# Reordering loads, stores' waits and the weight transposes of a fused transformer block

### What is the reference?

```python
# x: (4, 2048, 512) f32, 16 heads of 32
x = x + attention(layernorm(x))          # q, k, v projections, softmax over 2048 keys, out @ Wo.T + bo
# scores = q k^T / sqrt(32), plus 0.1 where |i - j| <= 2
x = x + ffn(layernorm(x))
# ffn: rows of x and of the weight in blocks of 32, each scaled by max|block| / 7.5 and rounded
# to the fp6 (e2m3) grid, scaled back, then xd @ wd.T + bias
```

### What was edited?

It has four parts. In the last part of the kernel, the residual load of chunk c+3 in step c becomes that of chunk c+2. The eighteen first loads of keys and queries are issued three to a chunk, between the stores of chunks 5 to 10. The waits for the projections' last stores move from the end of `project` into the queue of the second stage, ahead of the loads that read those stores (the wait for the bias rows in the output is also put ahead of the first accumulating store). The FFN weights are turned and split in chunk 1 instead of chunk 0.

```diff
+            def load_first(i, r):
+
+                tile, parts, loaded, u = ((k_even, (k_hi_d, k_lo_d, k_hi_d), k_loaded, i) if i < QC else
+                                          (q_st, (q_hi_d, q_hi_d, q_lo_d), q_loaded, i - QC))
+                sp.dma_start(f32(tile[r * HD:(r + 1) * HD, u]),
+                             parts[r][u].rearrange("(h d) t -> d h t", d=HD)).then_inc(loaded[u], 16)
+
+            def chunk(c, more, first=False, second=False, last=False, beside=lambda n: None):
...
+                    beside(n)
...
-                if first:
+                if second:
                     sp.wait_ge(wd_lo_done, KB)
...
             chunk(0, True, True)
-            with sp.Fori(1, QC + 1) as c:
+            chunk(1, True, second=True)
+            with sp.Fori(2, QC + 1) as c:
                 chunk(c, True)
-            load_first()
-            with sp.Fori(QC + 1, NCH - 2) as c:
+            for s in part_out:
+                sp.wait_ge(s, 64 * QC)
+            sp.wait_ge(late_out, 64)
+            for i in range(QC + 2):
+                chunk(QC + 1 + i, True, beside=lambda n: load_first(i, n // 2 - 1) if n in (2, 4, 6) else None)
+            with sp.Fori(2 * QC + 3, NCH - 2) as c:
                 chunk(c, True)
             chunk(NCH - 2, False)
             store_xb(NCH - 1)
             chunk(NCH - 1, False, last=True)
-            sp.wait_ge(shift_loaded, 16)
-            sp.wait_ge(late_out, 64)
-            sp.wait_ge(xb_out, 16 * NCH)
-            sp.wait_ge(bias_out, 16 * NCH)
-            for s in part_out:
-                sp.wait_ge(s, 64 * NCH)
-            sp.wait_ge(v_out, 16 * NHG * NCH)
...
+                    if n >= 4 and second:
+                        fw_part(n - 4)
...
-                    if t == 3 and first:
-                        fw_parts()
...
+                    if 4 <= n < 4 + KB and second:
+                        act.wait_ge(wd_turned, n - 3)
+                        nc.scalar.activation(wd_hi[:, n - 4, :], ps_t[:, n - 4, :], ACT.Copy).then_inc(wd_hi_done, 1)
...
-                    for k in range(KB):
-                        act.wait_ge(wd_turned, k + 1)
-                        nc.scalar.activation(wd_hi[:, k, :], ps_t[:, k, :], ACT.Copy).then_inc(wd_hi_done, 1)
...
             for n in range(NP):
-                if n == 10:
+                products(0, n)
+            turn(1)
+            for n in range(NP):
+                if n == 3:
                     turn_weights()
-                products(0, n)
-            with pe.Fori(1, NCH - 3) as c:
+                products(1, n)
+            with pe.Fori(2, NCH - 3) as c:
...
+            sp.wait_ge(v_out, 16 * NHG * (NCH - 1))
             load_v(0, 0)
             load_v(0, 1)
+            for s in part_out:
+                sp.wait_ge(s, 64 * NCH)
             load_q(2)
             load_v(0, 2)
             load_v(0, 3)
+            sp.wait_ge(v_out, 16 * NHG * NCH)
+            sp.wait_ge(late_out, 64)
+            sp.wait_ge(xb_out, 16 * NCH)
+            sp.wait_ge(bias_out, 16 * NCH)
...
                 if c + 2 < NCH:
                     load_o(c + 2)
                     load_rec(c + 2)
-                if c + 3 < NCH:
-                    load_xb(c + 3)
+                if 1 <= c < NCH - 2:
+                    load_xb(c + 2)
...
+                if c == 0:
+                    pool.wait_ge(bias_out, 16 * NCH)
```

More of the change, by code:

```diff
@@ L93, in build @@
                   sem("ones_set"), sem("max_scored"), sem("max_taken"), sem("max_row"), sem("shift_loaded"))
-        project(nc, sem, ident, band_f, stream, x_ch, wq, wk, wv, wo, bq, bk, bv, bo, ocr_bias, ffn_w, ffn_b, out_ch,
+        stores = ([sem(f"part_out{i}") for i in range(4)], sem("v_out"), sem("late_out"), sem("xb_out"), sem("bias_out"))
+        project(nc, sem, ident, band_f, stream, stores, x_ch, wq, wk, wv, wo, bq, bk, bv, bo, ocr_bias, ffn_w, ffn_b, out_ch,
                 q_hi_d, q_lo_d, k_hi_d, k_lo_d, v_d, xb_d, wo_hi_d, wo_lo_d, wd_hi_d, wd_lo_d)
-        attend_and_finish(nc, sem, ident, band_f, stream, q_hi_d, q_lo_d, k_hi_d, k_lo_d, v_d, xb_d, wo_hi_d, wo_lo_d, wd_hi_d,
+        attend_and_finish(nc, sem, ident, band_f, stream, stores, q_hi_d, q_lo_d, k_hi_d, k_lo_d, v_d, xb_d, wo_hi_d, wo_lo_d, wd_hi_d,
                           wd_lo_d, o_d, sum_d, rec_d, out_ch)
@@ L121, with project @@
 LN_STEPS = TT + 6
-def project(nc, sem, ident, band_f, stream, x_ch, wq, wk, wv, wo, bq, bk, bv, bo, ocr_bias, ffn_w, ffn_b, out_ch,
+def project(nc, sem, ident, band_f, stream, stores, x_ch, wq, wk, wv, wo, bq, bk, bv, bo, ocr_bias, ffn_w, ffn_b, out_ch,
             q_hi_d, q_lo_d, k_hi_d, k_lo_d, v_d, xb_d, wo_hi_d, wo_lo_d, wd_hi_d, wd_lo_d):
     q_st, k_even, part_max, neg_max, shift, q_loaded, k_loaded, ones_set, max_scored, max_taken, max_row, shift_loaded = stream
+    part_out, v_out, late_out, xb_out, bias_out = stores
     x_loaded, b_loaded, w_hi_done, w_split = sem("x_loaded"), sem("b_loaded"), sem("w_hi_done"), sem("w_split")
@@ L138, in project @@
     proj_done, bank_free, part_hi = sem("proj_done"), sem("bank_free"), sem("part_hi")
[L139 to L142, removed]
+    bo_loaded, xb_ready = sem("bo_loaded"), sem("xb_ready")
     fw_loaded, fw_quant, wd_turned, wd_hi_done, wd_lo_done = (
         sem("fw_loaded"), sem("fw_quant"), sem("wd_turned"), sem("wd_hi_done"), sem("wd_lo_done"))
-    wo_loaded, wo_hi_done, wo_split, late_out = sem("wo_loaded"), sem("wo_hi_done"), sem("wo_split"), sem("late_out")
+    wo_loaded, wo_hi_done, wo_split = sem("wo_loaded"), sem("wo_hi_done"), sem("wo_split")
     NP = 3 * KB
@@ L243, in load_x @@
                 sp.dma_start(xin[:], x_ch[c]).then_inc(x_loaded, 16)
-            def load_first():
-                for s in part_out:
-                    sp.wait_ge(s, 64 * QC)
-                sp.wait_ge(late_out, 64)
[L250 to L259, removed]
+            def load_first(i, r):
[4 more added lines that the diff above has]
+            def chunk(c, more, first=False, second=False, last=False, beside=lambda n: None):
                 for n in range(2 * NHG):
@@ L347, in fw_scale_back, with fw_part @@
                                         ALU.mult).then_inc(fw_quant, 1)
-            def fw_parts():
-                for k in range(KB):
-                    v.wait_ge(wd_hi_done, k + 1)
-                    nc.vector.tensor_tensor(wd_lo[:, k, :], ps_t[:, k, :], f32(wd_hi[:, k, :]),
-                                            ALU.subtract).then_inc(wd_lo_done, 1)
+            def fw_part(k):
+                v.wait_ge(wd_hi_done, k + 1)
+                nc.vector.tensor_tensor(wd_lo[:, k, :], ps_t[:, k, :], f32(wd_hi[:, k, :]),
+                                        ALU.subtract).then_inc(wd_lo_done, 1)
             def take(c, n):
@@ L367, in take, with chunk @@
                         nc.vector.tensor_reduce(neg_max[:], part_max[:, 0], AX.X, ALU.max, negate=True).then_inc(max_row, 1)
-            def chunk(c, more, split_w=lambda n: None, first=False, take=lambda c, n: None):
+            def chunk(c, more, split_w=lambda n: None, first=False, second=False, take=lambda c, n: None):
                 split_w(0)
@@ L407, in _ @@
             chunk(0, True, split_w, True)
-            with v.Fori(1, NCH - 3) as c:
+            chunk(1, True, second=True)
+            with v.Fori(2, NCH - 3) as c:
                 chunk(c, True)
@@ L421, in split_w, with chunk @@
                 nc.scalar.activation(w_hi[:, n], w_raw[:, n], ACT.Copy).then_inc(w_hi_done, 1)
-            def chunk(c, more, split_w=lambda n: None, first=False):
+            def chunk(c, more, split_w=lambda n: None, first=False, second=False):
                 split_w(0)
@@ L450, in _ @@
             chunk(0, True, split_w, True)
-            with act.Fori(1, NCH - 1) as c:
+            chunk(1, True, second=True)
+            with act.Fori(2, NCH - 1) as c:
                 chunk(c, True)
@@ L526, in _, with attend_and_finish @@
                     ahead(c, n)
-def attend_and_finish(nc, sem, ident, band_f, stream, q_hi_d, q_lo_d, k_hi_d, k_lo_d, v_d, xb_d, wo_hi_d, wo_lo_d, wd_hi_d,
+def attend_and_finish(nc, sem, ident, band_f, stream, stores, q_hi_d, q_lo_d, k_hi_d, k_lo_d, v_d, xb_d, wo_hi_d, wo_lo_d, wd_hi_d,
                       wd_lo_d, o_d, sum_d, rec_d, out_ch):
```

### What does the profiler show before the change?

The page is one execution under the profiler, slowest core; times in us unless marked ns, Lnnn a source line. Parts: engine busy times, 40 slices in busy tenths (PEclk is TensorE's granted clock), DMA queues, the critical chain, the costliest instruction groups (busy, mean ns, idle before and its releaser), DMA issues.

```text
span 4354.2 us, 59922 instructions
## 1 busy us (share of the span) xinstructions
PE 4061.6 (93%) x21328; PEld 2558.6 (59%) x21328; DVE 3330.7 (76%) x5630; ACT 2409.8 (55%) x4651; POOL 3006.1 (69%) x1118
## 2 busy tenths in 40 slices
PE   7989989999999999999999999999999999767776
PEld 6868865555555555555555555555555555455555
DVE  5434568888888888888888888888888888455554
ACT  2212216667766676667667666666667766322221
POOL 2101108888888888888888888898998988423332
PEclk9999999999999999999999999999999999888888
DMA  7788758999999999999999999999999998734444
GB/s 264 234 245 238 233 153 176 191 199 198 195 204 186 209 186 203 197 192 204 190 208 186 210 190 197 198 196 204 185 211 191 202 199 188 183 105 115 114 115 83
DMA packets 292268, 825.14 MB, mean 190 GB/s; under 512 B 28832, under 2 KB 95392, under 8 KB 229536
## 3 DMA queue, kind: packets, MB, share of 16 engines
q0 software_dynamic: 72960, 486.57, 56.9%
q1 hardware_dynamic: 219040, 335.09, 27.7%
HBM read 211.82 MB, written 156.24 MB: 85 GB/s over the span
## 4 chain that ended last, share of the span: by engine, by line
PE 55%; DVE 14%; DMA 7%; ACT 3%; POOL 3%; issue 2%; SPq 1%; POOLq 0%; ACTq 0%
PE ps_a L859 19%; PE ps_a L845 19%; PE ps_b L824 16%; DVE part_max L1036 8%; DVE p_sb L1063 3%; DMA k_even<-rec_d 2%; ACT p_sb L1012 2%; DMA pair<-rec_d 2%; PE ps_b L870 1%; SPq L719 1%; DVE pair L1118 1%; POOL pair L1202 1%; DMA o_first<-o_d 1%; POOL o_first L1224 1%; POOL p_sb L1224 1%
## 5 line engine op out<-in xcount | busy, mean ns | idle before, releaser
L1036 DVE TENSOR_REDUCE part_max<-ps_b 128x1 f32<-128x512 f32 x4016 | 2464.1, 678 | 368.2 <-PE ps_b L824 368.0
L1202 POOL TENSOR_TENSOR pair<-p_sb 128x2048 f32<-128x2048 f32 x512 | 2455.9, 4817 | 67.0 <-ACT p_sb L1012 47.4
L1012 ACT ACTIVATE p_sb<-ps_a 128x512 f32<-128x512 f32 x4096 | 2084.0, 616 | 713.9 <-PE ps_a L845 709.9
L859 PE MATMUL ps_a<-p_sb,v_sb 128*32 128x512 f32 x8192 | 990.0, 600 | 34.3 <-DVE p_sb L1063 22.9
L845 PE MATMUL ps_a<-q_st,k_odd 97*128 97x512 f32 x2048 | 844.7, 415 | 18.4 <-ACT p_sb L1012 16.6
L845 PE MATMUL ps_a<-q_st,k_even 97*128 97x512 f32 x2048 | 844.4, 412 | 15.4 <-PEq L164 14.0
L824 PE MATMUL ps_b<-k_odd,q_st 96*128 96x512 f32 x2048 | 813.3, 397 | 0.0
L824 PE MATMUL ps_b<-k_even,q_st 96*128 96x512 f32 x1968 | 782.7, 398 | 0.0
L845 PEld LDWEIGHTS ps_a<-q_st,k_odd 97*128 97x128 f32 x2048 | 388.3, 190 | 342.8 <-issue 212.9
L845 PEld LDWEIGHTS ps_a<-q_st,k_even 97*128 97x128 f32 x2048 | 387.6, 189 | 330.7 <-issue 228.2
L859 PEld LDWEIGHTS ps_a<-p_sb,v_sb 128*32 128x32 f32 x8192 | 223.5, 109 | 517.0 <-ACT p_sb L1012 327.3
(11 more groups left out here) (111 smaller groups left out, 2870.2 us busy)
## 6 DMA issues: line engine op xcount, KB each, us to landing
pair<-pair POOLq DMA_DIRECT2D x448, 1024.0 KB, 8.9
q_st<-q_hi_d SPq DMA_DIRECT2D x128, 256.0 KB, 7.2
xin<-in_x SPq DMA_DIRECT2D x16, 1024.0 KB, 8.3
xb_d<-xb SPq DMA_DIRECT2D x16, 1024.0 KB, 5.3
q_hi_d<-s_hi SPq DMA_DIRECT2D x64, 256.0 KB, 6.2
q_lo_d<-s_lo SPq DMA_DIRECT2D x64, 256.0 KB, 7.2
k_hi_d<-s_hi SPq DMA_DIRECT2D x64, 256.0 KB, 2.6
k_lo_d<-s_lo SPq DMA_DIRECT2D x64, 256.0 KB, 3.2
```

Source lines behind the costliest of these rows:

```text
L859: last = nc.tensor.matmul(ps_a[h * HD:(h + 1) * HD, RING_S, :], v_sb[:, kt, h * HD:(h + 1) * HD], p_sb[:, s % SLOTS, h, :], start=(kt == 0 ...
L1012: nc.scalar.activation(p_sb[:, s % SLOTS, h, :], ps_s[:, (HG * s + h) % RING_S, :], ACT.Exp, scale=SCALE).then_inc(p_ready, 1)
L1036: nc.vector.tensor_reduce(part_max[:, unit % 2, col, n:n + 1], ps_m[:, max_place(unit, j) % RING_M, :], AX.X, ALU.max).then_inc(max_taken, 1)
L1202: nc.gpsimd.tensor_tensor(pair[:, m % PAIR_RING], p_sb[:, s % SLOTS], p_sb[:, (s + 1) % SLOTS], ALU.add).then_inc(paired, 1)
```

### How long did it take before?

| | before |
|---|---|
| median of three runs | 4355.88 us (4349.39 to 4359.87) |
| profiled execution, its own time | 4355.95 us |
| its span | 4354.2 us |
| TensorE (PE) busy | 4061.6 us, 93% |
| VectorE (DVE) busy | 3330.7 us, 76% |
| ScalarE (ACT) busy | 2409.8 us, 55% |
| GpSimd (POOL) busy | 3006.1 us, 69% |
| mean granted TensorE clock | 0.97 |
| DMA | 825.14 MB, mean 190 GB/s |

### Did it help?

Run time went down by 4.2%.

The changed kernel took 4170.22 us (median of four runs, 4166.14 to 4178.3), against 4356.91 us for the kernel before, measured beside it (4349.39 to 4359.87). The ratio is 0.9576, 95% interval 0.9556 to 0.9596: about 187 us less. The profiled execution has a span of 4176.5 us. It was the slowest of the four (4178.3 us), so the two traces stand 178 us apart and the medians 187.

What follows compares the result with a forecast made beforehand. The prediction took TensorE to bound the output chunks after the change, at 25 to 26.5 us a chunk. Its sum was 4356 - 144 - 12 - 9 - 6 = 4185 us, between 4150 and 4245.

Steps and rivals of the forecast that it cites:

- The main cause: Output chunks: SyncE's residual load of chunk c+3 waits for chunk c's last sums, holding the output and reciprocal loads behind it.
- How the wait reached the end of the kernel: Output chunks: late loads, GpSimd's scaling 4.9 us, ScalarE's high-part copies before the square root; VectorE loses 13.5 us each wait.
- The next bound and its size: Output chunks: without the 13.5 us wait, TensorE's own 26.1 us (granted clock 0.86) sets 25 to 26.5 us a chunk.
- TensorE as the only bound: Output chunks: the rest, without the 13.5 us, is less than TensorE's own 26.1 us, so TensorE becomes the bound.
- The burst of first loads: Between 215 and 300 us: TensorE idles 16 us around eighteen loads; spreading them returns about 12 us.
- The waits for the last stores: Between 620 and 662 us: TensorE idles 14 us; not waiting for the last stores before attention returns about 9 us.
- The weights turned later: Between 40 and 100 us: TensorE idles 10.6 us; turning the FFN weights in the next chunk returns about 6 us.
- The term of the output chunks: Output chunks: the new residual load order saves 11.1 us in each of 13 periods, 144 us.
- The three small terms: Before the output chunks: spread first loads 12 us, no wait for last stores 9 us, FFN weights turned later 6 us.

### Why was the prediction right in cause and a little short in size?

**The main cause.** The output chunks were held by one semaphore wait in SyncE's program. Ahead of the loads of attention output and reciprocals stood a load of the residual x that waited for the last sums of a chunk. With that load moved one chunk later in the queue, and nothing else changed, the kernel went from 4351.76 to 4198.41 us (153 us). With it put back in the changed kernel, the time went from 4170.22 to 4325.79 us (156 us), and the period back to 36.2 us. With the residual loads issued from ScalarE's queue instead, released by the same sums, the kernel of before took 4192.76 us. There the loads of attention output, which had been held, took 16.1 us instead of 7.9 us to land, and it made no difference. The place in the queue was the cause, not the traffic.

**How the wait reached the end of the kernel.** The prediction followed it from the late reciprocals through GpSimd's scaling to ScalarE, which stood in its copies before it reached the next square root, and to VectorE, which lost 13.5 us a chunk there. That step was right: from 3787 us on this wait of VectorE came to 211.3 us in fifteen times before, and to 25.0 us in fifteen times after, of which 19.9 are one wait in the first chunk.

**The next bound and its size: mis-sized.** The prediction took 26.1 us a chunk as TensorE's own work and a period of 25 to 26.5 us, so 144 us in all. The measured period is (4129.49 - 3809.46) / 13 = 24.6 us, and the output chunks gave 158.5 us in the traces. The 26.1 us had been read at a granted clock of 0.86, between the two levels (1.2 and 2.4 GHz), with TensorE idle ten microseconds or more in each chunk. In the trace of before, 24 products of the output projection (L890) take longer right after such an idle stretch than the next 24, one turn later:

```profile
4299.82 7.76 PE ps_b L890 x24
4307.58 1.75 PE ps_a L920 x16
4309.32 5.56 PE ps_b L890 x24
```

TensorE had been idle 10.95 us before the first line. The granted clock was 0.50, the lower level, in the stretch from 4299.82 to 4303.5 us, and 1.00 for the turn and the products behind it. The difference, 7.76 less 5.56 us, is 2.2 us, as much as 26.1 us was too long by. Once the idle time was gone, the granted clock was 1.00 over eleven chunks, and where TensorE sets the pace alone the same work took 23.87 us. The Trainium skill, page "TensorE: Matmul & The Clock Gate", section "What's actually happening", says that the throttled clock is the default and that activity releases it; by that rule the trace agrees, from 0.84 before to 1.00 after.

**TensorE as the only bound: half right.** Of the thirteen steady chunks after, nine were 23.8 to 24.1 us long, with TensorE alone in the chain of waits, and four were 25.4 to 27.8 us long and waited for VectorE. That is where the mean of 24.6 us comes from. With one of the three products of the output projection left out, which takes 3.7 us of TensorE's work from each chunk, the kernel gained only 12 us in all. VectorE, at 53% before, is 86% busy now and lies right behind. The prediction's own numbers left the rest of the chain at 36.9 less 13.5, or 23.4 us. Against 26.1 us for TensorE that looked well out of the way; against the measured 23.87 us it is half a microsecond behind.

**The burst of first loads: right in size, partly by luck.** The prediction counted 12 us for spreading the eighteen first loads of keys and queries over six chunks. Putting the burst back cost 13 us, with 2 to 25 us left open by the intervals. But in the trace the chunk with the burst is 18.8 us longer (54.2 against 35.4 us), more than the 12 us counted, and some 7 us of this do not reach the output chunks.

**The waits for the last stores: size not resolved.** The prediction counted 9 us for starting attention before the last stores of the projections have landed. In the trace attention starts 10 us earlier, but ScalarE then sits idle 7.2 us because the first values are not loaded yet, a cost that the prediction did not count. Putting the waits back cost 8 us by the medians and 5 by the ratios, with intervals that overlap, and the two traces are only 1.2 us apart when the output chunks begin.

**The weights turned later: right in sign, most of it given back.** The prediction counted 6 us for turning the FFN weights in chunk 1 instead of chunk 0. In the trace chunks 1 and 2 start 12 us earlier, and at chunk 3 only 4.3 us are left. The stores of the split weights moved one chunk on as well, and ScalarE's wait for a store behind them moved with them: 11.7 us in chunk 1 before, 13.9 us in chunk 2 after. So chunk 2 takes 43.5 us instead of 35.4. No kernel with this part alone was run.

**The sum.** The forecast was 4185 us and the measured time 4170.22 us. The term of the output chunks was 144 us; it gave 158.5 us in the traces and 153 to 156 us in the runs, so it accounts for 9 to 14.5 us of the 15 us. The three small terms were forecast at 27 us together and brought 26 us by the medians (the kernel with those three parts alone took 4325.79 us against 4351.76 us; 23 to 38 us by the interval). That their sum came out is in part luck, since the steps behind each of them did not go as counted.

### What carries over to other kernels?

Where a stage repeats at a period that no engine fills, read the queue that issues its loads in program order, and ask of every wait in it which loads stand behind it that do not need it. A load that needs a late release goes one step later or on another queue. To put it last in its step is not enough: here it stood last and held the loads of the next step. That its transfer then overlaps the others cost nothing that could be seen here, while they started early. For the bound that comes next, price TensorE's work at the clock that it gets when it does not idle, and look at the second busiest engine as well, since it may be less than a microsecond behind.

### What did the runs show of the hardware?

In these traces VectorE and GpSimd slow each other when both read SBUF, and the denser stage brought them together. The first group is GpSimd's scaling in the kernel before, the second the same in the kernel after, 3790 to 4140 us (busy us, mean ns of one, idle before):

```profile
L1224 POOL TENSOR_TENSOR o_first<-o_first,k_even 128x512 f32<-128x512 f32 x16 | 19.7, 1259 | 103.2 <-DMA k_even<-rec_d 103.2
```

```profile
L1229 POOL TENSOR_TENSOR o_first<-o_first,k_even 128x512 f32<-128x512 f32 x28 | 58.3, 2112 | 34.3 <-DMA k_even<-rec_d 34.3
```

The mean rose from 1259 to 2112 ns with the same shape. These scalings fall beside VectorE's rounding steps, which read two tiles from SBUF and take up to 3.4 us there instead of 2.3. The scalings of the other chunks (`p_sb<-p_sb,pair`), beside which VectorE takes its inputs in part from PSUM, stayed at 1285 ns (1254 before). In the other direction, VectorE's tiny operations on 128x4 elements, in the timeline of the kernel after, while GpSimd splits, and (last line) in a chunk where GpSimd's split had ended:

```profile
3894.76 1.34 DVE L112 TENSOR_TENSOR mom<-stats 128x4 f32<-128x4 f32 x1
3896.03 1.34 DVE L113 TENSOR_TENSOR mom<-stats 128x4 f32<-128x4 f32 x1
...
4114.45 0.16 DVE L112 TENSOR_TENSOR mom<-stats 128x4 f32<-128x4 f32 x1
```

and GpSimd's split in the same timeline:

```profile
3892.24 5.11 POOL L1233 TENSOR_TENSOR q_st<-p_sb,k_even 128x512 fp32r<-128x512 f32 x4
```

They take 1.34 us, about one GpSimd operation (5.11 / 4 = 1.28 us), instead of 0.16 us. These waits lie in the chain of the chunks whose period is 25 to 28 us, and not in that of the chunks with 23.9 us. That they lengthen the period is read from the chain; no kernel was run to separate it. In the kernel with the residual loads on ScalarE's queue, the mean of the same GpSimd scalings was 1781 ns and no steady chunk was longer than 24.3 us. The Trainium skill, page "SBUF — State Buffer", section "SBUF: two separate sides", says that a VectorE operation with two SBUF inputs and a GpSimd operation that reads SBUF take turns at a shared port pair, an exclusive lock that is held for a whole instruction. The traces agree with that: the small operations wait for one whole GpSimd operation, whatever their own size.
